# Expert layers: tokens sorted by pair of experts, sums in SBUF, sent home by accumulating DMAs

**Trace summary.** The page is one execution under the profiler, slowest core; times in us unless marked ns, Lnnn a source line. Parts: engine busy times, 40 slices in busy tenths (PEclk is TensorE's granted clock), DMA queues, the critical chain, the costliest instruction groups (busy, mean ns, idle before and its releaser), DMA issues. The chain is left out here.

```text
span 2174.5 us, 43662 instructions
## 1 busy us (share of the span) xinstructions
PE 1433.8 (66%) x15364; PEld 776.1 (36%) x15364; DVE 1566.5 (72%) x3010; ACT 961.3 (44%) x2183; POOL 293.5 (13%) x331
## 2 busy tenths in 40 slices
PE   4589999999999999858994740000000087758992
PEld 2214444444444444446662430000000033355661
DVE  5598888887888887154444747998999899844442
ACT  4417777776777777722552731001222100023551
POOL 6000000000000000035535000000000000045633
PEclk9759999999999999957997755555555598958996
DMA  3461111111111100113322158003233100014322
GB/s 98 124 168 27 27 27 28 28 34 45 28 27 28 27 3 3 50 47 112 113 64 55 63 113 196 0 0 65 48 54 59 49 0 0 0 45 123 110 62 80
DMA packets 142707, 121.30 MB, mean 56 GB/s; under 512 B 18273, under 2 KB 122018, under 8 KB 142114
## 3 DMA queue, kind: packets, MB, share of 16 engines
q1 hardware_dynamic: 102194, 85.19, 15.8%
q10 hardware_dynamic: 32112, 16.54, 3.2%
q0 software_dynamic: 8192, 16.79, 2.7%
HBM read 60.85 MB, written 46.68 MB: 49 GB/s over the span
## 5 line engine op out<-in xcount | busy, mean ns | idle before, releaser
L704 DVE TENSOR_REDUCE att_negmax<-att_ps_max 128x1 f32<-128x1024 f32 x512 | 613.9, 1221 | 110.7 <-PE att_ps_max L575 89.9
L692 ACT ACTIVATE att_probs<-att_ps_prob 128x512 f32<-128x512 f32 x1024 | 561.3, 598 | 242.9 <-PE att_ps_prob L590 231.7
L575 PE MATMUL att_ps_max<-av_k_op,av_q_op 81*32 81x512 bf16 x4096 | 417.6, 403 | 42.5 <-DMA av_q_op<-terms_q 18.2
L590 PE MATMUL att_ps_prob<-av_q_op,av_k_op 99*32 99x512 bf16 x4096 | 406.8, 385 | 9.2 <-ACT att_probs L692 1.2
L607 PE MATMUL att_ps_acc<-att_probs,att_vq 128*32 128x256 f32 x4096 | 308.1, 381 | 0.0
L1777 PE MATMUL out_ps_y<-all_bo_row,all_ones 1*128 1x128 f32 x2 | 0.8, 484 | 439.4 <-PEq L104 439.4
L1050 PE MATMUL moe_moe_ps_h<-all_w_all,moe_moe_xgT 128*128 x368 | 200.6, 628 | 5.9 <-DVE moe_moe_xgT L1200 5.7
L1205 DVE TENSOR_TENSOR moe_moe_hs<-moe_moe_gate,moe_moe_ps_h 128x256 f32<-128x256 f32 x184 | 77.5, 421 | 168.4 <-ACT moe_moe_gate L1103 164.4
L575 PEld LDWEIGHTS att_ps_max<-av_k_op,av_q_op 81*32 81x32 bf16 x4096 | 109.2, 98 | 183.1 <-DVE att_negmax L704 80.4
L590 PEld LDWEIGHTS att_ps_prob<-av_q_op,av_k_op 99*32 99x32 bf16 x4096 | 108.0, 95 | 174.1 <-ACT att_probs L692 130.8
L1777 PEld LDWEIGHTS out_ps_y<-all_bo_row,all_ones 1*128 1x128 f32 x2 | 0.5, 308 | 439.7 <-issue 439.7
(11 more groups left out here) (232 smaller groups left out, 2035.2 us busy)
## 6 DMA issues: line engine op xcount, KB each, us to landing
expert_out<-moe_moe_ysb ACTq DMA_DIRECT2D x184, 64.0 KB
av_k_op<-terms_k SPq DMA_DIRECT2D x48, 216.0 KB
av_q_op<-terms_q SPq DMA_DIRECT2D x144, 72.0 KB
moe_moe_xg<-expert_rows SPq DMA_DIRECT2D x40, 256.0 KB, 4.7
solve_M_and_windows<-solve_X SPq DMA_DIRECT2D x16, 256.0 KB, 3.4
solve_M_and_windows<-solve_k SPq DMA_DIRECT2D x16, 256.0 KB, 4.3
terms_q<-qkv_parts_q SPq DMA_DIRECT2D x8, 384.0 KB, 2.6
terms_k<-qkv_parts_k SPq DMA_DIRECT2D x8, 384.0 KB, 3.2
```

The source lines that it names most:

```text
L575: mm = pe.matmul(ps_max[c * STRIP:(c + 1) * STRIP, a % 2, k * CH:(k + 1) * CH], q_op[s][0:R_ALL, h, at:at + STRIP], k_op[s][0:R_ALL, h, k ...
L590: mm = pe.matmul(ps_prob[c * STRIP:(c + 1) * STRIP, j % 2, :], k_op[s][0:R_END, h, at:at + STRIP], q_op[s][0:R_END, h, half * CH:(half + 1 ...
L692: act.activation(probs[:, j % PROBS, :], ps_prob[:, j % 2, :], ACT.Exp).then_inc(s_exp, 1)
L704: dve.tensor_reduce(negmax[:, s % 2, a:a + 1], ps_max[:, a % 2, :], AX.X, ALU.max, negate=True).then_inc(s_maxed, 1)
```

**Starting point.**

| | us |
|---|---|
| median of 3 runs | 2177.62 |
| profiled execution: its time, its span | 2176.2, 2174.5 |
| first layer: first normalised tile starts | 938.7 |
| first layer: first and last matmul group of the passes' up projection start | 1004.0, 1160.6 |
| first layer: last pass's output sent off, last tile added | 1164.2, 1189.4 |
| first layer norm operation of the next block | 1196.4 |
| second layer: first up projection, last one | 1973.8, 2130.4 |
| second layer: last pass's output sent off, last tile added | 2134.0, 2158.4 |
| store of the output issued, landed | 2165.4, 2174.1 |

**Task.**

```python
x = hidden_states.reshape(-1, H)                       # 4096 x 128, layer-normed
probs = jax.nn.softmax(x @ gate_w, axis=-1)            # 8 experts
top_w, top_i = jax.lax.top_k(probs, 2)
top_w = top_w / jnp.sum(top_w, axis=-1, keepdims=True)
route = route.at[jnp.arange(m)[:, None], top_i].set(top_w)
for e in range(8):
    h = silu(x @ w1[e]) * (x @ w3[e])                  # 128 -> 256
    out = out + route[:, e:e + 1] * (h @ w2[e])        # 256 -> 128
```

**Modification.** A token is moved once. Tokens are sorted over the whole layer by the unordered pair of their experts (28 pairs), without gaps between pairs, so 4096 tokens fill exactly 32 tiles. A row is 144 floats wide: the 128 channels, the weight of each of the 8 experts, and the token's number. All scatters wait for the slots of all 32 tiles. A plan lists which experts each tile needs, at most 91 pairs of tile and expert; a pass loads its tile of rows by a register address, scales the hidden values by the weight of its expert, and VectorE adds the output into an SBUF buffer `y` at a register address. The residual is written to DRAM at the layer's start; GpSimd adds each finished tile of `y` to its tokens' rows there by an indirect DMA with addition. After the first layer `g.x` is read back in four pieces; in the second these rows are the output itself, and the store at the end goes. The zeroing in the attention goes too.

```diff
@@ attend
-            for gi, k in enumerate(TILES):
-                sp.dma_start(scr.xg[gi].rearrange("(k p) c -> p k c", p=P),
-                             zeros[:, :].unsqueeze(1).to_broadcast([P, k, P])).then_inc(s_zeroed, 16)
             max_rows(0, 0)
@@ moe
+PAIRS = E * (E - 1) // 2
+NPASS = 2 * NT + PAIRS - 1
+COL_W, COL_ID, ROW = P, P + E, 144
+NXIN = 8
+BACK = 8
@@ sync
-            for gi in range(NG):
-                sp.wait_ge(s_scat[gi], 16 * 2 * GROUPS[gi] * (layer + 1))
...
-                    sp.dma_start(xg[:, gi % 2, k:k + n, :], src[:, k:k + n, :]).then_inc(s_load[gi][k // PIECE], 16)
+            sp.dma_start(resid_tiles, g.x[:, :, :]).then_inc(s_kept, 16)
+            sp.wait_ge(s_plan, 1)
+            sp.wait_ge(s_scat, landed)
+            for n in range(NPASS):
+                if n >= NXIN:
+                    pair = (n - NXIN) // 2
+                    sp.wait_ge(s_gturn, pair + 1)
+                    sp.wait_ge(s_mine, pair + 1)
+                row = sp.value_load(row_at[0:1, n:n + 1], min_val=0, max_val=(NT - 1) * P)
+                sp.dma_start(xin[:, n % NXIN, :], scr.xg[bass.ds(row, P), :]).then_inc(s_load[n % NXIN], 16)
...
+            sp.wait_ge(s_back, landed)
+            if norm_next:
+                for i in range(NT // BACK):
+                    some = slice(i * BACK, (i + 1) * BACK)
+                    sp.dma_start(g.x[:, some, :], resid_tiles[:, some, :]).then_inc(s_home[i], 16)
@@ gpsimd
-            scatter(0)
-            scatter(1)
-            for gi in range(NG):
-                if gi + 2 < NG:
-                    scatter(gi + 2)
-                gather(gi)
+            pool.wait_ge(s_slot, 1)
+            for t in range(NT):
+                pool.indirect_dma_start(scr.xg, bass.IndirectOffsetOnAxis(slot[:, t:t + 1], 0), xr[:, t, :],
+                                        None).then_inc(s_scat, 16)
+            pool.wait_ge(s_kept, 16)
+            pool.wait_ge(s_rid, 16)
+            for t in range(NT):
+                pool.wait_ge(s_sum, min(2 * t + PAIRS + 1, NPASS))
+                pool.indirect_dma_start(resid, bass.IndirectOffsetOnAxis(ids[:, t, 0:1], 0), y[:, t * P:(t + 1) * P],
+                                        None, compute_op=ALU.add).then_inc(s_back, 16)
@@ scalar
-            def take_y(n):
-                act.wait_ge(s_y, n + 1)
-                wait_used(act, s_store[n % 4], 16 * (n // 4))
-                act.activation(ysb[:, n % 4, :], ps_y[n % 2][:, 0:P], ACT.Copy).then_inc(s_yout, 1)
...
-                act.dma_start(scr.yg[gi][k * P:(k + 1) * P, :], ysb[:, n % 4, :]).then_inc(s_store[n % 4], 16)
@@ vector: router
+            def count_pairs():
+                for i in range(E - 1):
+                    n = E - 1 - i
+                    dve.tensor_tensor(member[:, pairs_of(i), 1:NT + 1],
+                                      both[:, :, i:i + 1].rearrange("p t o -> p o t").to_broadcast([P, n, NT]),
+                                      both[:, :, partners(i)].rearrange("p t e -> p e t"),
+                                      ALU.mult).then_inc(s_chain, 1)
...
+                dve.tensor_reduce(chosen[:, :], member[:, :, 1:NT + 1], AX.X, ALU.add).then_inc(s_chosen, 1)
+            def place_all():
+                dve.wait_ge(s_pos, 1)
...
+                chain.done(dve.tensor_tensor_scan(place[:, :, :].rearrange("p k t -> p (k t)"),
+                                                  carry[:, :, :].rearrange("p k t -> p (k t)"),
+                                                  member[:, :, :].rearrange("p k t -> p (k t)"), 0.0,
+                                                  ALU.mult, ALU.add))
+                chain.done(dve.tensor_tensor(picked[:, :, :], member[:, :, 1:NT + 1], place[:, :, 1:NT + 1], ALU.mult))
+                chain.done(dve.tensor_reduce(slot_f[:, :], picked[:, :, :].rearrange("p k t -> p t k"), AX.X, ALU.add))
+                dve.tensor_scalar(slot[:, :], slot_f[:, :], -1.0, None, ALU.add).then_inc(s_slot, 1)
...
+            find_best(1)
+            count_pairs()
+            weigh()
+            dve.wait_ge(s_carry, 2)
+            place_all()
+            dve.wait_ge(s_tables, 6)
+            plan()
@@ vector: passes
+            def scales(j):
...
+                dve.tensor_tensor(mine[:, j % 2, 0:n, :], xin[:, at0:at0 + n, COL_W:COL_W + E],
+                                  which[:, 2 * j:2 * j + n, :], ALU.mult).then_inc(s_mine, 1)
+                dve.wait_ge(s_mine, j + 1)
+                dve.tensor_reduce(scale[:, 2 * j:2 * j + n], mine[:, j % 2, 0:n, :], AX.X,
+                                  ALU.add).then_inc(s_scale, 1)
             def product(n):
...
-                dve.tensor_tensor(hs[:, n % 2, :], gate[:, n % 2, :], ps_h[n % 2][:, 1, :], ALU.mult).then_inc(s_h, 1)
+                dve.scalar_tensor_tensor(out=hs[:, n % 2, :], in0=gate[:, n % 2, :], scalar=scale[:, n:n + 1],
+                                         in1=ps_h[n % 2][:, 1, :], op0=ALU.mult, op1=ALU.mult).then_inc(s_h, 1)
-            def add(gi, t):
...
+            def add(n):
+                row = dve.value_load(row_at[0:1, n:n + 1], min_val=0, max_val=(NT - 1) * P)
+                dve.wait_ge(s_y, n + 1)
+                wait_used(dve, s_sum, n)
+                tile = y[:, bass.ds(row, P)]
+                dve.tensor_tensor(tile, tile, ps_y[n % 2][:, 0:P], ALU.add).then_inc(s_sum, 1)
@@ build
-        moe_layer(nc, g, ins, scr, "moe2", 1, False)
-        store(nc, out, g.x, "stored_out")
+        moe_layer(nc, g, ins, scr, "moe2", 1, False, out)
```

More of the change, by code:

```diff
@@ L852, in moe @@
-def moe(nc, g, ins, scr, phase, layer, norm_next):
+def moe(nc, g, ins, scr, phase, layer, norm_next, out=None):
     with ExitStack() as ctx:
         m = Mem(nc, ctx, phase)
-        NG = len(GROUPS)
         wall = g.w_all[:, :, :].rearrange("p e f -> p (e f)")
-        xn = m.sb("xn", [P, NT, P])
-        xnc = m.sb("xnc", [P, 2, CH])
+        xr = m.sb("xr", [P, NT, ROW])
+        xnc = m.sb("xnc", [P, 3, CH])
         earlier = m.sb("earlier", [P, P])
         rank = m.sb("rank", [P, E])
[L862 to L881, removed]
@@ new lines, in moe @@
+        first = m.sb("first", [P, NT])
+        lane = m.sb("lane", [P, 1])
+        names = m.sb("names", [P, E])
+        unit = m.sb("unit", [P, NT * E])
+        logits = m.sb("logits", [P, NT, E])
+        left = m.sb("left", [P, HALF, E])
+        at = m.sb("at", [P, HALF, E])
+        hot = m.sb("hot", [P, 2, NT, E])
+        best = m.sb("best", [P, 2, NT])
+        index = m.sb("index", [P, 2, NT])
+        both = m.sb("both", [P, NT, E])
+        carry = m.sb("carry", [P, PAIRS, NT + 1])
@@ L882, in moe @@
+        member = m.sb("member", [P, PAIRS, NT + 1])
+        place = m.sb("place", [P, PAIRS, NT + 1])
+        picked = m.sb("picked", [P, PAIRS, NT])
+        chosen = m.sb("chosen", [P, PAIRS])
+        ends = m.sb("ends", [P, PAIRS])
+        base = m.sb("base", [P, PAIRS])
+        slot_f = m.sb("slot_f", [P, NT])
+        slot = m.sb("slot", [P, NT], mybir.dt.uint32)
         gap = m.sb("gap", [P, 2, NT])
+        tanh = m.sb("tanh", [P, 2, NT])
         weight = m.sb("weight", [P, 2, NT])
-        xg = m.sb("xg", [P, 2, TMAX, P])
+        part = m.sb("part", [P, 2, NT, E])
@@ new lines, in moe @@
+        upper = m.sb("upper", [P, NT, PAIRS])
+        lower = m.sb("lower", [P, NT, PAIRS])
+        meet = m.sb("meet", [P, NT, E, E])
+        needed = m.sb("needed", [P, NT * E])
+        upto = m.sb("upto", [P, NT * E])
+        passed = m.sb("passed", [P, NT * E])
+        spot = m.sb("spot", [P, 1])
+        tile_no = m.sb("tile_no", [P, 1])
+        expert = m.sb("expert", [P, 1])
+        none = m.sb("none", [P, 1])
+        code = m.sb("code", [P, 2])
+        spread = m.sb("spread", [P, 2, P])
@@ L902, in moe @@
         s_tables = m.sem("tables")
+        s_ids = m.sem("ids_set")
         s_earlier = m.sem("earlier")
+        s_carry = m.sem("carry")
+        s_clear = m.sem("cleared")
         s_chain = m.sem("route_chain")
-        s_count = m.sem("counted")
+        s_chosen = m.sem("chosen")
         s_pos = m.sem("positions")
+        s_gap = m.sem("gap")
+        s_tanh = m.sem("tanh")
+        s_weight = m.sem("weights_in_rows")
         s_slot = m.sem("slots")
[L908 to L912, removed]
+        s_code = m.sem("code")
+        s_spread = m.sem("code_spread")
+        s_plan = m.sem("plan")
+        s_scat, s_back = g.s_scat, g.s_back
+        s_rid = m.sem("row_ids_loaded")
+        s_load = m.sems("rows_loaded", NXIN)
         s_gturn = m.sem("rows_turned")
         s_gT = m.sem("rowsT")
+        s_mine = m.sem("mine")
+        s_scale = m.sem("scale")
         s_up = m.sem("up")
@@ L932, in logits_of @@
[L932 to L936, removed]
+        turn_banks = [ps_t, ps_r, ps_g]
+        logits_of = [ps_y[h][:, 0:HALF * E].rearrange("p (t e) -> p t e", e=E) for h in range(2)]
+        before, total = ps_p[:, 0:PAIRS], ps_p[:, PAIRS:2 * PAIRS]
```

(158 more changed lines are left out.)

213 lines of the change are left out of this document (79 added, 134 removed).

**Estimate beforehand.** The prediction took TensorE to bound the passes, with nothing else running beside the expert layers. Its terms were 2177.6 + 45 - 3.4 - 8 - 29 - 2 = 2180 us, 8 times in 10 between 2160 and 2208.

**After the run.** Change in run time: +0.22%.

The kernel takes 2183.54 us with the change (median of 31 runs, 2177.42 to 2187.07) against 2178.39 before (31 runs, 2175.36 to 2183.52): a ratio of 1.0022, 95% interval 1.0017 to 1.0028, or 5 us slower: clear of the noise, and a quarter of a per cent. It is the near tie that was forecast, a little on the slow side. The profiled execution has a span of 2181.9 us, 7.4 more than before.

The account below looks back on a forecast made before the run.

Parts of the forecast that it names:

- The heads: Start of each expert layer, before its passes: grows from 67 us to some 89, so two layers lose 45 us.
- The 15 us: In the head, VectorE's work before the scatters: some 20 operations of 128 to 900 elements at about 1 ns an element.
- the 67 us of the window: Length of a layer's head in the kernel before, from which the forecast counted the growth to some 89 us.
- The passes: Both expert layers, bound by TensorE at 1.70 us a pass: one pass less in each gives 3.4 us.
- The first tail: End of first layer: 25 us of gathers and adds become one accumulating DMA and reading back, some 17 us: 8 less.
- The second tail: End of kernel: 40 us after the last output become about 11, one accumulating DMA and 7 us of block end: 29 less.
- The zeroing: In the attention: leaving out the writes of zeros may give 2 us.
- The strongest way to the other side: Heads grow by only 15 us a layer, because router and slot chain overlap better than added up; time 2165 us.

**Why the prediction was right, and where its terms were off.**

The forecast was a near tie at 2180 us (2160 to 2208), slower being the likeliest side, and 2183.5 came. The main cause is as forecast: all tokens are sorted at once, so no scatter can start before the slots of all 32 tiles are known, and the 32 scatters of a layer stand on the path, 42.4 us from the first issue to the end of the last in the first layer, with only the plan's 12 us beside them. So the heads, the stretches from the first normalised tile to the first pass, cost 50.5 us in the two layers, and that eats the 48.5 us by which the tails, from the last pass to the layer's end, became shorter. With the scatters replaced by one plain store, which does not sort, the kernel took 2116.3 us, 67 us less, 62 of them in the two heads.

- **The heads, forecast +45 us, measured +50.5.** The step was sound, its sum 5.5 us short. The new heads came out at 91.2 and 89.7 us where I had 89: the first is 24.5 us of router (27 estimated), 15.8 to the first scatter (15), 42.4 of scatters (40.3) and 8.6 from the last one to the first up projection (6). The 15 us rested on 1 ns an element; the row given for it (184 elements in 343 ns) says 1.9, but the long operations that count were near it, 1.09 us for 896 elements. Most of the miss is the old head: the forecast took the 67 us of the window for it, and it is 65.3 and 65.1 from first instruction to first instruction, 3.6 us in two layers. The scatters of the first layer took 2 us more because four of the first five were slow beside VectorE's plan: 2.06, 1.16, 1.25 and 1.40 us instead of 0.97. The first took longer by about the 1.08 us of the VectorE operation with two SBUF inputs that had started 0.07 us before it. By the Trainium skill, SBUF — State Buffer, section "SBUF: two separate sides", such an operation and a GpSimd instruction that reads SBUF shut each other out of a port pair for a whole instruction. The trace agrees where VectorE was first, 2.06 against 1.08 + 0.97 us. Where the scatter was first, by 0.06 us in the second layer, it took 1.05 us and the VectorE operation its usual 1.08, so there the trace does not show VectorE shut out. By the Trainium skill, Perfetto Trace Analysis, section "DMA Instruction — SWDGE (GPSIMD)", the record of such a DMA covers the making of its descriptors and not the transfer. The trace agrees: the record has 0.97 us and the data landed after 2.3 in the median.
- **The passes, forecast -3.4 us, measured +2.3.** This step failed. It said that TensorE's work is all that counts, that VectorE has room, and that one pass less is a gain. VectorE had room in the mean, but the product of gate and up projection is in TensorE's loop: TensorE turns its result next. With the scale in it the product takes 0.479 us instead of 0.422, and two passes in a row take 3.47 us instead of 3.41. With the product put back to two inputs they took 3.40 again, and all passes 4.5 us less; that is most of the 5.7 us by which the forecast was off, and the other 1.2 are about what the passes differ by between executions. The register load before each sum, 82 us of idle VectorE in all, was harmless there: without it the passes took 316.9 us against 316.8.
- **The first tail, forecast -8 us, measured -16.4.** The step that priced it (25 us of gathers and adds become 17) left out the block's end, though the forecast had put the same 7 us into the second tail. In the old kernel 6.7 us passed between the last add (1189.7) and the next block (1196.4): GpSimd's drain, its last instruction in a block, ended only at 1195.6. Most of the other 1.7 us is the new end, 15.5 us from the last sum to the next block. With the change the drain of 7.3 us began at 1194.1 and ended at 1201.4, under the reading back and its statistics, which lasted until 1208.9; the next block then began 0.7 us later. The drain has a price of its own: with the last 16 gathers of each layer left out of the old kernel it took 9.2 us with no indirect DMA in flight, and the output's store waited for it.
- **The second tail, forecast -29 us, measured -32.1.** The mechanism was right. With this layer's rows read back as in the first layer and then stored, the tail was 26.7 us and not 11.4, so 15.3 us come from adding in the output and 16.8 from the gathers and adds. The size was off at the new end: from the last sum to the end of the span it took 8.2 us and not 11, for the drain began 0.4 us before the last accumulating DMA and had only 5.3 us left after it.
- **The zeroing, forecast -2 us, measured nothing.** With the zeroing put back the changed kernel took 2183.4 us, as without it (2183.5). The queue held by zeros until 142 us was free before its next DMA was issued at 144.8, and without the zeroing the same DMA was issued no earlier (145.9); the profile before showed that it was free, and the term should have been left out.

The errors, +5.5, +5.7, -8.4, -3.1 and +2 us, add up to 1.7 us, but to 24.7 without their signs: that the sum came so close is largely luck. The two large terms, longer heads against shorter tails, were right in kind, and the balance within them is what made the near tie. The strongest way to the other side that I named, a head only 15 us longer, did not come: they were 25.9 and 24.5 us longer. It would need scatters that begin before the last tile is placed, which no run tried.

**What to carry to other kernels.**

A global sort halves the scatters but puts a barrier ahead of them: count the moves that could overlap before and can't any more, not the bytes saved. A loop that one engine fills in the mean still became longer, by 60 ns in two passes, when another engine's operation whose result it takes next became 57 ns longer; ask which operations are in the loop, not how idle their engine is. Results that can be added where they are wanted save the way back and the store, and the end of a block with many indirect DMAs, where GpSimd's drain took 7 to 9 us here, should have something else to run beside it.

**What the runs showed of the hardware that was not expected.**

- GpSimd's drain at the end of a block goes on after its last indirect DMA is issued: 3.1 us with 32 in a layer (plain store), 5.3 with 64 (the change), 8.5 with 128 (before), and 9.2 in all with 112 and none in flight. It is longer in blocks with more of them, but these kernels differ in other ways too, and 112 took more than 128 left over. That the number sets the length is not shown, nor what the drain does in that time.
- An accumulating indirect DMA of 128 rows of 512 bytes costs GpSimd 1.56 us, a gather of as many such rows 0.95, and both are followed by at least 0.30 us. One every 3.5 to 3.6 us kept up with the passes.
- Before a sum with its register load VectorE stood 0.28 to 0.65 us, and without the load it did not; the passes, which TensorE bounds, became no shorter (316.9 us against 316.8).
- A scatter that began 0.07 us after a VectorE operation with two SBUF inputs (1.08 us) took 2.06 us; one that began 0.06 us before it took 1.05. The same pair of values stands in every profile of a kernel with these scatters.
